# Two convolution channels moved to TensorE in a hybrid state-space, attention and mixture-of-experts block

## The chip, the cores and the metric

The kernel runs on one core of a Trainium2 chip. The metric is the device time of one launch in microseconds; the kernel before takes 6664.43 us (median of three runs). The engines of a core are named as the profile names them: PE (TensorE, matrix products), PEld (its weight loads), DVE (VectorE), ACT (ScalarE), POOL (GpSimd) and SP (SyncE, which issues the DMAs). Each engine works off its own list of instructions in order; semaphores tie the lists together.

## What is computed

Sixteen images of 192 channels and 32 x 32 pixels go through three residual branches. The change lies in the first one, whose core is:

```python
zxbcdt = useq @ in_proj_w.T                    # z: 384, xBC: 448, dt: 12 columns
dt = softplus(zxbcdt[..., 384 + 448:] + dt_bias)
xBC = conv3x3_depthwise(xBC, conv_w) + conv_b  # x: 384 channels, B: 32, C: 32
xBC = silu(xBC)
# chunks of 128 tokens, 12 heads of 32 channels
dA_cs = cumsum(dt * A)                         # within a chunk
att = (C @ B.T) * exp(dA_cs_i - dA_cs_j) * dt_j, lower triangle only
y = att @ x + exp(dA_cs) * (C @ state);  state = state * decay + B.T @ (decay_to_end * dt * x)
x1 = image + (layernorm(y + D * x) * z) @ out_proj_w.T
```

Attention with six heads and a layer of four experts (two of them chosen per token) follow, each with a layer norm ahead and a residual behind it.

## The kernel before

One image after the other passes `front`. Images 1 to 14 run in a loop on every engine, images 0 and 15 stand outside it as copies. The expert layer of image i is not computed in its own pass: its 48 units (`unit`: five products `up`, a Gelu pair on ACT, a subtraction on POOL for the low half, five products `down`) are spread over the pass of image i + 1, so the pass of image 0 has none. There is no scheduler: each engine's order is the order in which its function is written. `psum_plan` lists every use of a PSUM bank; a use waits until the use before it on the same bank was read by the engine named there.

The stage that the change touches opens each pass. PE projects the normalised image into seven tiles of 128 rows (ten products each, `five` twice): tiles 0 to 2 are the x channels, tile 3 (`G`) the B and C channels, tiles 4 to 6 are z. Units 0 to 11 of the image before are put between them: three after each of tiles 0, 1, 2 and 3; the last two `down` of each six (`finish`) come after tiles 2 and 4. ACT copies tiles 0 to 3 into one of two padded images (`x_pad`, tile m into slot m % 2), so tile 2 has to wait until tile 0 is convolved, and tile 3 for tile 1. DVE convolves the four tiles one after the other, nine operations each (L663, L665): 1024 elements for an x tile, 512 for B and C, which stand as two half images on 64 rows each. After tile 1, 2 and 3 it does one of the three parts of `time_steps` (softplus and dt * A), and it adds the expert outputs of the first six units (`add_outputs(0)`) after tile 1 and of the next six after tile 3. ACT's softplus needs an Exp (L1057) and a Ln (L1067); ACT loads a table whenever the function's set changes.

Then comes the chunk loop, eight laps. A lap transposes x (`xt`, L1271), forms the decays (L1321) from `da_rep`, which POOL fills, copies and transposes C and B (`c4`), forms the exponents `d` (L1338, three groups) from `ramp`, which POOL fills in 2 operations (L924), and the product of C and B (`cb`, L1343). ACT takes Exp of `d` into `att`, DVE multiplies `att` by `cb` (L706), and PE forms the output product `y` of the chunk before (L1352 to L1359). There is one `att`, so ACT's Exp of the next lap waits for `y`. POOL clears `state_bd` when the first `xt` is there, then fills `da_rep` and `ramp`. No expert unit stands in the chunk loop.

Of the kernel before, what the change touches and what calls it, by code (L numbers as in the profile page):

```python
# [7 lines left out]
P = 128  # L8
# [9 lines left out]
IMG = 32  # L18
TOK = IMG * IMG
CH = TOK // P  # L20
# [47 lines left out]

def psum_plan():
# [6 lines left out]
    for k, (m, n) in enumerate((m, n) for m in range(CONV_TILES + G) for n in range(HALVES)):  # L76
        add(("proj", m, n), k % 3, "act")
        if (m, n) == (1, HALVES - 1):
            add(("dt",), 3, "dve")
    add(("ends",), 2, "act")  # L80
    for c in range(CH + 1):
        if c < CH:
# [3 lines left out]
            for g in range(G):  # L86
                add(("d", c, g), (3, 6, 7)[g], "act")
            add(("cb", c), 4, "dve")
        if c > 0:
            add(("y", c - 1), 2, "dve")  # L90
    for c in range(CH):
# [48 lines left out]
DVE_STEPS = 106  # L140
# [9 lines left out]
def hybrid_block(nc, images, ins, out):  # L150
    ctx = ExitStack()
    with ctx:
# [68 lines left out]
        z_t = sb("z_t", [P, G, TOK], F32, ssm)  # L221
        xs_all = sb("xs", [P, G * TOK + HTOK], F32, ssm)
# [60 lines left out]
        def bank(name):  # L283
# [9 lines left out]
               "conv_done": CONV_TILES, "silu_done": CONV_TILES, "ramp_ready": 2 * CH, "rep_ready": CH, "sbd_ready": CH, "state_ready": CH - 1,  # L293
# [85 lines left out]
        def _(sp):  # L379
# [19 lines left out]

            def residual(it):  # L400
# [18 lines left out]
            load_means()  # L419
            residual(0)  # L420
# [17 lines left out]
        def _(dve):  # L438
# [139 lines left out]
            def front(it, experts, more):  # L578
# [76 lines left out]
                for m in range(CONV_TILES):  # L655
                    dve.wait_ge(reader(("proj", m, 1)), read(it, ("proj", m, 1)))
                    rows = IMG if m < G else IMG // 2
                    conv_sum = (xs[:, m] if m < G else bc_t).rearrange("p (a b) -> p a b", a=rows)
                    for t in range(9):
                        win = window(m, t // 3, t % 3, rows)  # L660
# [230 lines left out]
        def _(pool):  # L891
# [11 lines left out]
            def front(it, experts):  # L903
# [3 lines left out]
                p.memset(x_pad[:, :, PITCH * (PAD - 1):], 0.0).then_inc(S["pad_zero"], 1)  # L907
# [20 lines left out]
                pool.wait_ge(S["filled"], full(it, ("xt", 0))).then_inc(passed, 1)  # L928
                p.memset(state_bd[:], 0.0).then_inc(S["sbd_ready"], 1)
# [5 lines left out]
                make_ramp(0)  # L935
                repeat_da(1)
# [32 lines left out]
        def _(act):  # L969
# [30 lines left out]
            def front(it, experts, more):  # L1000
# [15 lines left out]
                def projected(m):  # L1016
                    for n in range(HALVES):
                        ps = bank(("proj", m, n))
                        if m == G:
                            grid = x_pad[:, m % 2, 0:PAD * PITCH].rearrange("p (a b) -> p a b", b=PITCH)  # L1020
# [5 lines left out]
                            if n == 1:  # L1026
                                s.activation(grid[rows, 1 + IMG // 2, :], grid[rows, PAD - 1, :], ACT.Copy)
# [600 lines left out]
```

## Time and profile before

| | |
|---|---|
| three runs, median (lowest to highest) | 6664.43 us (6661.04 to 6672.59) |
| the profiled execution, its own time | 6668.53 us |
| its span, first to last instruction | 6666.8 us |
| mean granted TensorE clock | 0.921 |
| PE busy | 5731.0 us (86%) |
| DVE busy | 4192.4 us (63%) |
| ACT busy | 3486.8 us (52%) |
| POOL busy | 1634.7 us (25%) |

Busy shares are means over stages that are limited by different engines. The rows below stand at their start time in microseconds from the start of the span, and nearly all belong to the opening stage of one pass, that of image 2, which begins at 859.6 us; the pass of image 3 begins its convolution at 1266.1 us.

### The profile page before, as it was taken

To read this page: it belongs to the slowest core of one execution; us is meant where nothing else is said; L and a number is where in the kernel's file an instruction comes from. 1 tells how busy PE (TensorE), PEld (TensorE's weight loads), DVE (VectorE), ACT (ScalarE), POOL (GpSimd) and SP (SyncE) were. 2 spreads that over 40 slices of the span, in tenths; PEclk is the share of its full clock that TensorE was granted. 3 is DMA by queue.
4 is the path that set the end of the run, shared out by engine and by line. 5 is a ranking of instruction groups with operands and counts; after the bars stand their busy time and mean duration, and the time that the engine had idled before them with its cause. 6 is when DMAs were issued, how large, how long until landed. Compare 5 with 4: busy or idle time off the path is not lost.

```text
span 6666.8 us, 103057 instructions
## 1 busy us (share of the span) xinstructions
PE 5731.0 (86%) x32848; PEld 3953.3 (59%) x32848; DVE 4192.4 (63%) x8213; ACT 3486.8 (52%) x6098; POOL 1634.7 (25%) x1268
## 2 busy tenths in 40 slices
PE   4788989888898888988889898898988889889899
PEld 3456556665656666565565666665656565666656
DVE  6566576665766657576665766657666576666652
ACT  2335555555555555555555455565555555555554
POOL 1013132231312213132231322313222131321314
PEclk8779989999898998989999899898989989899999
DMA  1000000000000000000000000000000000000000
GB/s 56 6 9 8 9 8 3 11 8 12 6 3 11 8 11 6 3 12 8 11 8 9 5 7 11 8 9 8 3 11 8 12 6 3 11 8 11 6 3 8
DMA packets 22844, 61.11 MB, mean 9 GB/s; under 512 B 4752, under 2 KB 5776, under 8 KB 22288
## 3 DMA queue, kind: packets, MB, share of 16 engines
q1 hardware_dynamic: 22288, 54.11, 2.8%
q8 instruction: 298, 4.88, 0.3%
q14 instruction: 258, 2.11, 0.1%
HBM read 41.52 MB, written 12.58 MB: 8 GB/s over the span
## 4 chain that ended last, share of the span: by engine, by line
PE 59%; DVE 17%; issue 10%; ACT 10%; POOL 2%; DMA 1%; ACTq 0%; SPq 0%; DVEq 0%; POOLq 0%
PE h_ps L1196 10%; PE front_ps L1196 8%; PE front_ps L1461 6%; DVE xs L665 6%; PE front_ps L1271 4%; PE front_ps L1445 4%; PE h_ps L1432 3%; PE front_ps L1474 3%; PE front_ps L1352 3%; PE front_ps L1355 2%; PE front_ps L1392 2%; PE y_ps L1233 2%; PE y_ps L1229 2%; PE y_ps L1234 2%; PE y_ps L1231 2%
## 5 line engine op out<-in xcount | busy, mean ns | idle before, releaser
L900 POOL TENSOR_TENSOR h_lo<-h_raw,h_hi 128x512 fp32r<-128x512 f32 x768 | 1082.2, 1414 | 4020.6 <-ACT h_hi L984 4020.6
L1196 PE MATMUL h_ps<-ffn_in,w 128*128 128x512 f32 x3840 | 1092.5, 419 | 85.0 <-ACT h_hi L984 48.5
L983 ACT ACTIVATE h_raw<-h_ps,b 128x512 f32<-128x512 f32 x768 | 529.0, 689 | 938.6 <-PE y_ps L1234 646.4
L1196 PEld LDWEIGHTS h_ps<-ffn_in,w 128*128 128x128 f32 x3840 | 728.1, 198 | 292.6 <-ACT h_hi L984 77.8
L1003 ACT ACTIVATE probs<-front_ps 128x512 f32<-128x512 f32 (+3 forms) x1152 | 506.1, 489 | 621.4 <-PE front_ps L1448 377.2
L783 DVE TENSOR_REDUCE mx<-h_ps 128x1 f32<-128x512 f32 (+1 forms) x960 | 494.3, 554 | 425.8 <-PE h_ps L1432 265.6
L665 DVE SCALAR_TENSOR_TENSOR xs<-x_pad,conv_w,xs 128x1024 f32<-128x1024 f32 (+1 forms) x512 | 714.7, 1396 | 18.2
L984 ACT ACTIVATE h_hi<-h_ps,b 128x512 fp32r<-128x512 f32 x768 | 523.8, 682 | 0.0
L1461 PE MATMUL front_ps<-probs,ones 128*32 128x512 f32 (+3 forms) x2304 | 509.8, 521 | 0.0
L1461 PE MATMUL front_ps<-probs,v_tok 128*32 128x512 f32 (+3 forms) x2304 | 509.8, 521 | 0.0
L1445 PEld LDWEIGHTS front_ps<-q_t,k_t 98*128 98x128 f32 x1152 | 223.3, 202 | 417.0 <-ACT probs L1003 254.7
L1445 PE MATMUL front_ps<-q_t,k_t 98*128 98x512 f32 (+3 forms) x1152 | 437.6, 437 | 21.0 <-ACT probs L1003 21.0
L1196 PE MATMUL front_ps<-x_hat,w_in 128*128 128x512 f32 x1120 | 332.9, 454 | 81.0 <-ACT acc L1003 59.2
L1229 PE MATMUL y_ps<-h_hi,w 128*128 128x512 f32 x768 | 316.1, 412 | 89.1 <-DVE acc L493 89.1
L1233 PE MATMUL y_ps<-h_lo,w 128*128 128x512 f32 x768 | 322.5, 420 | 67.5 <-POOL h_lo L900 67.1
L1432 PE MATMUL h_ps<-k_t,q_t 96*128 96x512 f32 (+1 forms) x960 | 339.4, 417 | 35.6 <-DVE k_t L776 17.5
L983 ACT ACT_TABLE_LOAD x181 | 232.2, 1283 | 204.9 <-PE h_ps L1196 203.9
L1196 PEld LDWEIGHTS front_ps<-x_hat,w_in 128*128 128x128 f32 x1120 | 247.5, 225 | 153.2 <-ACT acc L1003 59.2
L485 DVE SCALAR_TENSOR_TENSOR y_ps<-y_ps,b,gate_rows 128x512 f32<-128x512 f32 x256 | 181.4, 754 | 210.2 <-PE y_ps L1234 208.2
L1234 PE MATMUL y_ps<-h_lo,w 128*128 128x512 f32 x768 | 312.2, 406 | 0.0
L1231 PE MATMUL y_ps<-h_hi,w 128*128 128x512 f32 x768 | 309.0, 402 | 0.0
L1230 PE MATMUL y_ps<-h_hi,w 128*128 128x512 f32 x768 | 308.8, 402 | 0.0
(237 smaller groups left out, 11326.7 us busy)
## 6 DMA issues: line engine op xcount, KB each, us to landing
x_res<-x_tokens_dram SPq DMA_DIRECT2D x16, 768.0 KB, 4.2
x_raw<-x_dram SPq DMA_DIRECT2D x16, 512.0 KB, 4.0
x_raw<-x_dram SPq DMA_DIRECT2D x32, 256.0 KB, 5.0
out_dram<-acc SPq DMA_DIRECT2D x32, 256.0 KB, 2.3
group_mean<-group_mean_dram SPq DMA_DIRECT2D x16, 256.0 KB, 5.2
out_dram<-acc SPq DMA_DIRECT2D x32, 128.0 KB, 2.8
w_raw<-w_dram SPq DMA_DIRECT2D x4, 768.0 KB, 4.7
w_raw<-w_dram SPq DMA_DIRECT2D x4, 576.0 KB, 3.8
```

The costliest lines, as they stand in the source:

```text
L665: last = v.scalar_tensor_tensor(conv_sum, win, w, conv_sum, ALU.mult, ALU.add)
L783: v.reduce_max(mx[:, k:k + 1], bank(("max", h, k))[:, 0:n], AXX).then_inc(S["drained_dve"], 1)
L900: p.tensor_tensor(h_lo[:, u % 2, :], h_raw[:, u % 2, :], h_hi[:, u % 2, :].bitcast(F32), ALU.subtract).then_inc(S["h_lo_ready"], 1)
L983: s.activation(h_raw[:, u % 2, :], up_ps(u), ACT.Gelu, bias=b1[:, col:col + 1])
L984: s.activation(h_hi[:, u % 2, :], up_ps(u), ACT.Gelu, bias=b1[:, col:col + 1]).then_inc(S["h_hi_ready"], 1)
L1003: s.activation(dst, src, func, **kw).then_inc(S["drained_act"], 1)
L1196: last = mm(dst, l, r, start=start and i == 0, stop=stop and i == 4)
L1229: mm(y, w[:, 0:P], h_hi[:, h, :], start=ht == 0, stop=False)
L1233: mm(y, w[:, 0:P], h_lo[:, h, :], start=False, stop=ht == HT - 1)
L1432: last = mm(ps[:, 0:n], q_t[0:3 * AD, h % 2, tok(t)], k_t[0:3 * AD, h % 2, c0:c0 + n], start=True, stop=not diagonal)
L1445: last = mm(ps[:, 0:n], k_t[0:3 * AD + 2, h % 2, tok(t)], q_t[0:3 * AD + 2, h % 2, c0:c0 + n], start=True, stop=not diagonal)
L1461: last = mm(o[r:r + AD, :], w, probs[:, k % 4, 0:n], start=k < 3, stop=k in (4, 10, 11), skip_group_check=True)
```

## The change

The B and C tile is convolved by PE: nine products accumulate in one PSUM bank, each with a 128 x 128 diagonal matrix of one tap's weights as the stationary operand and a shifted window of a padded image as the moving one, all in fp32. The diagonals (`taps_bc`, 576 KB) are loaded for every image by a DMA of SP, into the part of `z_t` that the z tiles 5 and 6 fill later; the padded image of B and C lies behind them and is cleared by POOL. So `x_pad` holds only the three x tiles. ACT copies the sum out and applies Silu. On PE the order of the projections becomes 0, 1, 3, 2, 4, 5, 6, and the units stand three after tile 0, three after tile 1 and six after the nine products.

DVE does the three parts of `time_steps` inside the convolution of tiles 1 and 2. ACT takes Exp and Ln between the units. POOL fills `da_rep` and `ramp` of the first chunk before it waits for the first `xt`. In the second lap of the chunk loop PE forms the first `y` ahead of that lap's `d`.

```diff
+PROJECTIONS = (0, 1, G, 2, 4, 5, 6)
...
+        if (m, n) == (2, HALVES - 1):
+            add(("bc",), 3, "act")
...
+            def load_taps():
+                sp.dma_start(taps_bc, ins["taps_bc"]).then_inc(S["taps_in"], 16)
...
                 load_image(it + 1)
                 load_means()
+                sp.wait_ge(S["filled"], full(it, ("t2", CH - 1)))
+                load_taps()
...
-                for m in range(CONV_TILES):
+                for m in range(G):
...
+                        if (m, t) == (1, 2):
+                            time_steps(1)
+                        if (m, t) == (2, 1):
+                            time_steps(2)
+                        if (m, t) == (2, 6):
+                            time_steps(3)
                     last.then_inc(S["conv_done"], 1)
-                    if m > 0:
-                        time_steps(m)
...
+                p.memset(pad_bc, 0.0).then_inc(S["pad_zero"], 1)
...
-                pool.wait_ge(S["filled"], full(it, ("xt", 0))).then_inc(passed, 1)
-                p.memset(state_bd[:], 0.0).then_inc(S["sbd_ready"], 1)
...
                 make_ramp(0)
+                pool.wait_ge(S["filled"], full(it, ("xt", 0))).then_inc(passed, 1)
+                p.memset(state_bd[:], 0.0).then_inc(S["sbd_ready"], 1)
                 repeat_da(1)
...
+                    if m == 2:
+                        pe.wait_ge(S["taps_in"], at(it, "taps_in", 16))
+                        pe.wait_ge(reader(("proj", G, 1)), read(it, ("proj", G, 1)))
+                        pe.wait_ge(reader(before(("bc",))), freed(it, ("bc",)))
+                        for t in range(9):
+                            start = t // 3 * PITCH + t % 3
+                            win = pad_bc[:, start:start + IMG // 2 * PITCH].rearrange("p (a b) -> p a b", b=PITCH)[:, :, 0:IMG]
+                            last = mm(bank(("bc",)).rearrange("p (a b) -> p a b", a=IMG // 2), taps_bc[:, t, :], win, start=t == 0, stop=t == 8)
+                        last.then_inc(S["filled"], 1)
+                        if experts:
+                            for u in range(HT, 2 * HT):
+                                unit(it, u)
...
-                        pe.wait_ge(S["ramp_ready"], at(it, "ramp_ready", 2 * (c + 1)))
...
+                        if c != 1:
+                            exponent_sums(c)
...
                         last.then_inc(S["filled"], 1)
+                        if c == 1:
+                            exponent_sums(c)
```

PE, before: the rows behind the products of unit 5. L1196 into `front_ps` is a projection tile, into `h_ps` the `up` products of three units; L1229 to L1234 are one `down`.

```order
L1220 MATMUL h_ps<-gates_t,gate_pick 128x512
L1196 MATMUL front_ps<-x_hat,w_in 128x512 x10
...
L1196 MATMUL h_ps<-ffn_in,w 128x512 x15
L1229 MATMUL y_ps<-h_hi,w 128x512
L1230 MATMUL y_ps<-h_hi,w 128x512
L1231 MATMUL y_ps<-h_hi,w 128x512
L1233 MATMUL y_ps<-h_lo,w 128x512
L1234 MATMUL y_ps<-h_lo,w 128x512
L1196 MATMUL front_ps<-x_hat,w_in 128x512 x10
```

PE, after, at the same place (every line number is larger; L1216 is L1196 of before, L1249 to L1254 are L1229 to L1234):

```order
L1216 MATMUL front_ps<-x_hat,w_in 128x512 x10
L1336 MATMUL front_ps<-z_t 128x512 x9
L1216 MATMUL h_ps<-ffn_in,w 128x512 x15
L1249 MATMUL y_ps<-h_hi,w 128x512
L1250 MATMUL y_ps<-h_hi,w 128x512
L1251 MATMUL y_ps<-h_hi,w 128x512
L1253 MATMUL y_ps<-h_lo,w 128x512
L1254 MATMUL y_ps<-h_lo,w 128x512
```

The nine products of L1336 now stand between a projection tile and the three `up` of units 6 to 8, whose first `down` waits for DVE's `add_outputs(0)`.

ACT, before: the rows behind the Gelu of the last unit of this stage. L1038 is Silu, L1067 the Ln, `z_t` the copies of tiles 4 to 6, the last table load that of the Exp of the chunk loop.

```order
L1038 ACT_TABLE_LOAD
L1038 ACTIVATE xs<-xs,conv_b 128x1024 x2
L1003 ACTIVATE z_t<-front_ps 128x512 x6
L1067 ACT_TABLE_LOAD
L1067 ACTIVATE x<-x 128x96
L1038 ACT_TABLE_LOAD
L1038 ACTIVATE xs<-xs,conv_b 128x1024
L1038 ACTIVATE xs<-xs,conv_b 128x512
L1003 ACT_TABLE_LOAD
```

ACT, after, from the Ln (L1079) on; L1002 and L1003 are a unit's Gelu pair, L1058 is Silu.

```order
L1079 ACT_TABLE_LOAD
L1079 ACTIVATE x<-x 128x96
L1002 ACT_TABLE_LOAD
...
L1058 ACT_TABLE_LOAD
L1058 ACTIVATE xs<-xs,conv_b 128x1024 x2
L1058 ACTIVATE xs<-xs,conv_b 128x512
L1022 ACTIVATE z_t<-front_ps 128x512 x2
L1058 ACTIVATE xs<-xs,conv_b 128x1024
L1022 ACTIVATE z_t<-front_ps 128x512 x4
L1022 ACT_TABLE_LOAD
```

The Ln and two of its table loads went up between the units; one Silu, that of x tile 2, stands among the copies of z.

## Rows read from the trace of the kernel before

**Rows 1.** The page: busy time, one costly group (idle, releaser last), one DMA.

```profile
PE 5731.0 (86%) x32848; PEld 3953.3 (59%) x32848; DVE 4192.4 (63%) x8213; ACT 3486.8 (52%) x6098; POOL 1634.7 (25%) x1268
...
L1229 PE MATMUL y_ps<-h_hi,w 128*128 128x512 f32 x768 | 316.1, 412 | 89.1 <-DVE acc L493 89.1
...
w_raw<-w_dram SPq DMA_DIRECT2D x4, 576.0 KB, 3.8
```

**Rows 2.** Timeline of DVE, image 2: start, duration, line, work [idle before, releaser].

```profile
860.36 13.26 DVE L665 SCALAR_TENSOR_TENSOR xs<-x_pad,conv_w,xs 128x1024 f32<-128x1024 f32 x8
...
874.32 15.11 DVE L665 SCALAR_TENSOR_TENSOR xs<-x_pad,conv_w,xs 128x1024 f32<-128x1024 f32 x8
...
908.04 0.49 DVE L663 TENSOR_SCALAR xs<-x_pad,conv_w 128x512 f32<-128x512 f32 x1
908.56 7.18 DVE L665 SCALAR_TENSOR_TENSOR xs<-x_pad,conv_w,xs 128x512 f32<-128x512 f32 x8
919.39 0.26 DVE L645 TENSOR_TENSOR dt_t<-dt_t,x 128x96 f32<-128x96 f32 x1 [3.65 <-ACT x L1067]
...
931.83 1.89 DVE L706 TENSOR_TENSOR att<-att,h_ps 128x512 f32<-128x512 f32 x3
```

**Rows 3.** Groups by line and shape, DVE, all images (count, busy us, mean ns).

```profile
L665 DVE SCALAR_TENSOR_TENSOR xs<-x_pad,conv_w,xs 128x1024 f32<-128x1024 f32 x384 | 604.9, 1575 | 13.7
...
L665 DVE SCALAR_TENSOR_TENSOR xs<-x_pad,conv_w,xs 128x512 f32<-128x512 f32 x128 | 109.8, 858 | 4.5
```

**Rows 4.** Timeline of PE, image 2, opening stage and first laps of the chunk loop.

```profile
877.25 2.59 PE L1196 MATMUL front_ps<-x_hat,w_in 128*128 128x512 f32 x10
...
893.12 0.77 PE L1229 MATMUL y_ps<-h_hi,w 128*128 128x512 f32 x1 [6.87 <-DVE acc L493]
...
895.39 3.92 PE L1196 MATMUL front_ps<-x_hat,w_in 128*128 128x512 f32 x10
...
904.61 1.44 PE L1196 MATMUL h_ps<-ffn_in,w 128*128 128x512 f32 x5 [0.65 <-ACT h_hi L984]
...
912.33 4.79 PE L1196 MATMUL front_ps<-x_hat,w_in 128*128 128x512 f32 x20
920.07 0.46 PE L1310 MATMUL front_ps<-da_t,strict 128*128 128x96 f32 x2 [2.94 <-DVE da_t L646]
922.56 0.90 PE L1271 MATMUL front_ps<-ident,xs 128*128 128x128 f32 x3 [2.03 <-ACT xs L1038]
924.62 1.62 PE L1321 MATMUL front_ps<-upper,x 128*128 128x128 f32 x6 [1.17 <-POOL x L916]
...
936.00 0.49 PE L1352 MATMUL front_ps<-c_dec,state_bd 128*128 128x128 f32 x2
...
938.49 0.55 PE L1271 MATMUL front_ps<-ident,xs 128*128 128x128 f32 x3
...
942.06 0.48 PE L1343 MATMUL h_ps<-x,xs 32*128 32x128 f32 x2 [0.17 <-ACT x L1003]
```

**Rows 5.** Busy time by window: length, busy us (count) by engine, granted clock, DMA.

```profile
917.10:931.80 14.70, 8.04 (x26) 5.66 (x26) 6.10 (x14) 9.33 (x13) 5.32 (x6) 0.68 0.01 1
```

**Rows 6.** Timeline of PE, image 2, attention: fp32 products, two records each.

```profile
1100.87 0.62 PE L1461 MATMUL front_ps<-probs,v_tok 128*32 128x512 f32 x1
...
1101.33 0.59 PE L1461 MATMUL front_ps<-probs,v_tok 128*32 128x512 f32 x1
```

**Rows 7.** Timeline of ACT, image 2.

```profile
900.40 1.28 ACT L1057 ACT_TABLE_LOAD   x1
...
902.00 1.28 ACT L983 ACT_TABLE_LOAD   x1
...
938.70 0.60 ACT L1003 ACTIVATE att<-front_ps 128x512 f32<-128x512 f32 x1 [4.62 <-PE front_ps L1359]
```

**Rows 8.** Timeline of POOL, image 2, after the first `xt`.

```profile
923.61 0.42 POOL L929 MEMSET state_bd<- 128x384 f32 x1 [13.14 <-PE front_ps L1271]
...
924.43 1.56 POOL L924 TENSOR_SCALAR_AFFINE_SELECT ramp<-da_hi 128x1536 fp32r<-128x1536 f32 x1
```

More of the change, by code:

```diff
@@ L85, in psum_plan @@
             add(("c4", c), 5, "act")
-            for g in range(G):
+            for g in range(G if c != 1 else 0):
                 add(("d", c, g), (3, 6, 7)[g], "act")
@@ L90, in psum_plan @@
             add(("y", c - 1), 2, "dve")
+        for g in range(G if c == 1 else 0):
+            add(("d", c, g), (3, 6, 7)[g], "act")
     for c in range(CH):
@@ L1035, in silu @@
                 def silu(m):
-                    act.wait_ge(S["conv_done"], at(it, "conv_done", m + 1))
+                    if m < G:
+                        act.wait_ge(S["conv_done"], at(it, "conv_done", m + 1))
+                    else:
+                        act.wait_ge(S["drained_act"], read(it, ("bc",)))
                     x = xs[:, m] if m < G else bc_t
@@ L1282, in front @@
                 pe.wait_ge(S["xhat_ready"], at(it, "xhat_ready", 1))
-                for m in range(CONV_TILES + G):
+                for m in PROJECTIONS:
                     col = m * P if m < CONV_TILES else W_Z + (m - CONV_TILES) * P
@@ L1299, in front @@
                             gates_across(it)
-                        if m == 2:
+                            for u in range(0, 3):
+                                unit(it, u)
+                        if m == 1:
+                            for u in range(3, HT):
+                                unit(it, u)
+                        if m == G:
                             finish(it, 0)
@@ L1303, in front @@
                             finish(it, 1)
-                        for u in range(3 * m, 3 * m + 3 if m < 4 else 0):
-                            unit(it, u)
+                    if m == 2:
[9 more added lines that the diff above has]
+                            for u in range(HT, 2 * HT):
+                                unit(it, u)
                 pe.wait_ge(S["da_ready"], at(it, "da_ready", 1))
@@ L1310, in front, with exponent_sums @@
                 mm(bank(("ends",))[:, 0:CH * NH], strict[:], da_t[:].rearrange("p c h -> p (c h)"), start=True, stop=True).then_inc(S["filled"], 1)
+                def exponent_sums(c):
+                    pe.wait_ge(S["ramp_ready"], at(it, "ramp_ready", 2 * (c + 1)))
+                    if experts and c == 0:
+                        pe.wait_ge(S["y_added"], prev(it, "y_added", 2))
+                    for g in range(G):
+                        pe.wait_ge(reader(before(("d", c, g))), freed(it, ("d", c, g)))
+                        for k in range(2):
+                            last = mm(bank(("d", c, g)), strict_r[:], ramp[:, k, g * HPG:(g + 1) * HPG, :], start=k == 0, stop=k == 1)
+                        last.then_inc(S["filled"], 1)
                 pe.wait_ge(S["silu_done"], at(it, "silu_done", CONV_TILES))
@@ L1331, in front @@
                                             ident[r:r + D_STATE, r:r + D_STATE]).then_inc(S["filled"], 1)
-                        pe.wait_ge(S["ramp_ready"], at(it, "ramp_ready", 2 * (c + 1)))
-                        if experts and c == 0:
-                            pe.wait_ge(S["y_added"], prev(it, "y_added", 2))
-                        for g in range(G):
-                            pe.wait_ge(reader(before(("d", c, g))), freed(it, ("d", c, g)))
-                            for k in range(2):
-                                last = mm(bank(("d", c, g)), strict_r[:], ramp[:, k, g * HPG:(g + 1) * HPG, :], start=k == 0, stop=k == 1)
-                            last.then_inc(S["filled"], 1)
+                        if c != 1:
+                            exponent_sums(c)
                         if c > 0:
```

44 lines of the change are left out of this document (24 added, 20 removed).

## The prediction

> **What bounds the kernel now.** I read the page first: PE is busy for 86% of the span, DVE for 63%, ACT for 52% [rows 1]. Such means hide which engine is late in a stage, so I went on to one opening stage, that of image 2, in the timelines of DVE, PE and ACT. There DVE is late. From 859.6 us on its convolution runs without a gap: eight operations of tile 0, then of tile 1, end at 889.4 [rows 2]. Only then do `time_steps(1)` and `add_outputs(0)` come, and PE, which wants to begin the next `down`, has stood for 6.87 us when they are done [rows 4]. That is no accident of one image: the group of that product waits 89.1 us for DVE in all [rows 1], 5.9 us in each of the 15 passes that carry expert units. At the end of the stage the chain is DVE and ACT by turns: the B and C tile ends near 915.7, DVE waits 3.65 us for the Ln [rows 2], PE waits 2.94 us for `da_t`, 2.03 us for the last Silu, 1.17 us for `da_rep` [rows 4]. PE also pays for standing: behind the long wait ten projection products take 3.92 us, where later 20 take 4.79 [rows 4], and in the window from 917.1 to 931.8 the granted clock is 0.68, so that about two thirds of it are at 1.2 and one third at 2.4 GHz [rows 5].
>
> **The change, part by part.** I walk along PE from 877.25, where it begins projection 2 (after the change 3), to the first `xt` at 922.56 [rows 4]: 45.3 us now.
>
> What PE has to do there afterwards: five projection tiles (50 products), six `up` (30), eight `down` (40) and one gate row, 121 products. At 4.79 / 20 = 0.24 us each [rows 4] that is 29.0 us; their number does not change. New are nine fp32 products of 512 columns. No row shows one with a 128-wide stationary. The nearest are the attention's fp32 products of 512 columns with 32-wide ones: two records, the second 0.46 us behind the first [rows 6], so 0.92 us each, and 9 x 0.92 = 8.3 us. The lower bound is four passes at the 0.24 us of a single-pass product less its overlap, about 0.85 us each or 7.7; the upper, at full clock, is half of 1.62 / 3 us (three fp32 products of 128 columns at half clock [rows 4]) times four, 1.08 us each or 9.7. I take 8.3. At half clock the last row gives 2.16 us each, 19.4 in all.
>
> ACT's Exp and the copy of the sum stand ahead of unit 6's Gelu, so a table load comes behind that unit's `up`. Now the same detour runs from the load at 902.00 to the PE product that it frees at 904.61 [rows 4, 7], 2.6 us; one more `up` of 1.2 us covers part, and 1.4 us of PE wait remain. The Ln between units 9 and 10 costs ACT two loads and 0.3 us, 2.9 us [rows 7]; unit 9's Gelu should be over 1.1 us before unit 10's `up`, and the gate row that wants unit 10's Gelu has three more PE steps ahead of it, so I put this at nothing (if that cover is gone, 2 us).
>
> DVE falls off the path. 0.49 + 7.18 us go [rows 2], in the mean of all passes 8 x 0.86 us plus the first operation [rows 3]. Tile 1 and `add_outputs(0)` end near 891, and the `down` that waits for them comes only at 897.7, behind the nine products and three `up`. Tile 2, with the two other parts of `time_steps`, ends at about 908 (24 operations at 1.575 us in the mean [rows 3], their three first ones and some 6 us of the rest from 859.6). Its Silu stands in ACT's list among the z copies at 912, 4 us later. So `da_t` and every Silu are there when PE has its last z tile. POOL's `da_rep` and `ramp`, now not behind the first `xt`, too.
>
> The sum: 29.0 + 8.3 + 1.4 + 0.5 for the small product at 920.07 [rows 4] is 39.2 us, against 45.3. **First term: -6.1 us.**
>
> The head of the chunk loop, first `xt` at 922.56 to DVE's first product with `att` at 931.83 [rows 2, 4], takes 9.3 us now. POOL begins `state_bd` at 923.61 and the ramp at 924.43 [rows 8], so PE waits, and at the lower clock. The same PE work, a lap later at full clock, runs from 938.49 to the `cb` product at 942.06, 0.4 us long [rows 4]: 4.0 us; with DVE's masking of `cb`, 4.8. ACT's last z copy, the Exp's table load and three `att` groups run beside that and end about with it. **Second term: -4.5 us**; -1.5 if PE comes there at the lower clock.
>
> In lap 1, from that point to ACT's Exp of the second `d` at 938.70 [rows 7], 6.9 us pass, since three groups of `d` stand between `cb`'s operands and `y`. Afterwards: 1.9 us of DVE's product [rows 2], 0.5 for `cb`, 2.5 for `y` (936.00 to 938.49 [rows 4]), 0.6 for the first group of `d`, 0.2 to ACT, 5.7 us; ACT's next two groups wait for PE and give 0.1 back. **Third term: -1.1 us.** POOL has the second ramp ready, as it begins it when the first `d` is done, 3.1 us of work against 5.
>
> No cost lands elsewhere. SP's new wait (for the last `t2`) stands ahead of the load and of the second output store; that store waits for the last expert output, which comes after, so it is not held. The load has the size of one that lands in 3.8 us [rows 1], and over 40 us until its use. POOL's clearing of 596 more elements runs while PE still finishes the pass before. Later stages hang on this one's end alone, none begins at a fixed time, and their expert units are the same.
>
> Image 0 has no expert units: there PE waits with the nine products until DVE has read the dt bank, and ACT's order is as serial as before. I count it at zero, 5 us either way.
>
> Together -6.1 - 4.5 - 1.1 = -11.7 us in each of 15 passes, -176 us. The profiled execution took 6668.5 us, 4 over the median 6664.4; the saving is taken off the median: **6488 us**.
>
> One rule of the Trainium skill speaks against the Ln and Exp between the units. In the trace a table load and the Exp behind it are over in 1.60 us, from 900.40 to the next load at 902.00 [rows 7], and nothing else stands between. The page "ScalarE: Activation LUTs", section "What ACT_TABLE_LOAD costs", gives about 1283 ns for the load, as here, and about 1380 ns more for a drain at each switch, which these rows do not contain. By that rule unit 6's Gelu, the Ln detour and the Exp ahead of the chunk loop would each come 1.4 to 2.8 us later: a rival, priced below.
>
> **The rivals.**
> (a) PE's new wait drops the clock. When unit 6's Gelu is late by 1.4 us or more, PE stands just before six units. The long wait of 6.87 us was followed by 0.39 us a product in place of 0.24 [rows 4]. If 30 products ran so, 4.6 us of each pass would go back: -7.1 x 15 = -107, 6557 us. Against it: the wait is a fifth of that one, and PE has had dense work for 30 us before it.
> (b) The drain of the rule above does exist in this order: about 1.4 us at unit 6, 2.3 at the gate row after the Ln, 1.4 at the head's Exp, together 5.1, so -6.6 x 15 = -99, 6565 us. The rows of ACT speak against it.
> (c) More is gained: the products cost 7.7 us, the Gelu wait hides behind the copy of the sum, and PE stays at 2.4 GHz from the stage's start through the loop: -13.5 x 15 = -203, 6462 us.
> (d) Slower than before: the nine products, with a strided moving operand and weights that change each time, run at half clock (19.4 us), and PE stays there for the 90 products behind them (0.15 us each, 13.5): -11.7 + 11.1 + 13.5 = +12.9 x 15, 6857 us. It decides from 8.3 + 11.7 = 20 us on for the nine, 2.2 us each, if nothing else is slow. Against it: no product of 512 columns in the trace comes near this, and PE comes to them without a wait.
>
> **How the numbers follow.** Forecast 0.70, (a) 0.13, (b) 0.03, (c) 0.08, (d) 0.03; 0.03 remain for no change, if DVE and PE turn out to be tied by something that I have not seen. The forecast's own spread, from 9.7 us for the products and 1.5 us less in the head to (c), is 6462 to 6530. Taking in (a) and (b) but not (d), the range is 6460 to 6560. A difference of 0.2%, 13 us, is about what measurements of this kernel can tell from none: faster 0.94, within 0.2% 0.03, slower 0.03.
>
> **What would show it.** Right: PE's wait of 6.87 us for `acc` gone; the nine products 0.85 to 1.1 us apart at full clock; one wait of 1 to 2 us ahead of unit 8's `up`; first `xt` about 57 us after the convolution's start in place of 63; head under 5.5 us; the period from image to image at 394 to 395 us in place of 406.5. Wrong: products over 1.2 us apart, PE waiting for `acc`, `da_t` or a Silu in spite of the new order, or a granted clock below 0.9 between the nine products and the first laps.

## The result and the profile after

The changed kernel takes 6589.4 us (median of 4 runs, 6573.4 to 6594.2), against 6665.9 for the kernel before in the same comparison: a ratio of 0.9886, interval 0.9874 to 0.9899. The direction is as forecast, but 76 us were gained where the forecast had 176, and 6589 lies above its range of 6460 to 6560.

The page of the changed kernel: busy time, the product that had waited for `acc`, the load of the taps.

```profile
PE 5799.4 (88%) x33136; PEld 3971.3 (60%) x33136; DVE 4025.7 (61%) x8069; ACT 3479.6 (53%) x6097; POOL 1671.0 (25%) x1284
...
L1249 PE MATMUL y_ps<-h_hi,w 128*128 128x512 f32 x768 | 310.2, 404 | 0.0
...
z_t<-taps_bc_dram SPq DMA_DIRECT2D x16, 576.0 KB, 3.7
```

The 89.1 us of waiting for `acc` [rows 1] are gone: 0.0. So the main wait that the forecast named was there and was removed. What follows on PE, in image 2 of the changed kernel (timeline: start, duration, line, work, idle before and its releaser):

```profile
882.25 7.89 PE L1336 MATMUL front_ps<-z_t 128*128 128x512 f32 x18
...
894.07 1.44 PE L1216 MATMUL h_ps<-ffn_in,w 128*128 128x512 f32 x5 [1.61 <-ACT h_hi L1003]
...
905.11 0.50 PE L1240 MATMUL h_ps<-gates_t,gate_pick 64*128 64x512 f32 x1 [0.94 <-ACT h_hi L1003]
...
914.97 0.36 PE L1345 MATMUL front_ps<-da_t,strict 128*128 128x96 f32 x2
915.16 0.49 PE L1291 MATMUL front_ps<-ident,xs 128*128 128x128 f32 x3
...
921.82 0.48 PE L1383 MATMUL h_ps<-x,xs 32*128 32x128 f32 x2 [0.73 <-DVE att L724]
...
923.78 0.80 PE L1392 MATMUL front_ps<-c_dec,state_bd 128*128 128x128 f32 x2
...
925.41 1.22 PE L1354 MATMUL front_ps<-ramp,strict_r 128*128 128x512 f32 x2
...
931.23 0.73 PE L1354 MATMUL front_ps<-ramp,strict_r 128*128 128x512 f32 x2 [1.76 <-POOL ramp L943]
```

The nine products (18 records) begin at 882.25, and the next product begins at 889.58: 7.3 us, 0.81 each. Two waits for ACT remain, 1.61 us for Gelu's table and 0.94 us for the logarithm's detour. The waits for `da_t`, Silu and `da_rep` [rows 4] are gone. Then comes what no term of the forecast had: in lap 2 (laps count from 0) PE waits 1.76 us for POOL's third ramp. ACT (the two table loads around the logarithm, then the first Exp of laps 1 and 2), POOL's third ramp, and DVE:

```profile
900.90 1.28 ACT L1079 ACT_TABLE_LOAD   x1
...
902.49 1.28 ACT L1002 ACT_TABLE_LOAD   x1
...
926.67 0.60 ACT L1022 ACTIVATE att<-front_ps 128x512 f32<-128x512 f32 x1 [5.24 <-PE front_ps L1354]
...
935.95 0.60 ACT L1022 ACTIVATE att<-front_ps 128x512 f32<-128x512 f32 x1 [5.68 <-PE front_ps L1399]
```

```profile
928.05 1.55 POOL L943 TENSOR_SCALAR_AFFINE_SELECT ramp<-da_hi 128x1536 fp32r<-128x1536 f32 x1 [5.43 <-PE y_ps L1354]
929.55 1.55 POOL L943 TENSOR_SCALAR_AFFINE_SELECT ramp<-da_lo 128x1536 fp32r<-128x1536 f32 x1
```

```profile
910.60 1.42 DVE L500 SCALAR_TENSOR_TENSOR y_ps<-y_ps,b,gate_rows 128x512 f32<-128x512 f32 x2 [4.41 <-PE y_ps L1254]
...
919.81 1.88 DVE L724 TENSOR_TENSOR att<-att,h_ps 128x512 f32<-128x512 f32 x3
```

DVE now waits for PE (4.41 us ahead of `add_outputs(1)`), so it has left the path. On ACT, 9.28 us lie between the Exp of lap 1 and that of lap 2 (926.67 to 935.95). Before it was 6.47, one lap of the chunk loop, from 938.70 [rows 7] to this row:

```profile
945.17 0.60 ACT L1003 ACTIVATE att<-front_ps 128x512 f32<-128x512 f32 x1 [3.17 <-PE front_ps L1359]
```

To see what an image gains, I cut images at five of DVE's rows. An image begins where `gates_t` is written. The opening stage ends where `state` is cleared (first `xt`), the head at the first product with `att`. The laps reach to the layer norm's first row, and the start of attention runs from the cast of `q_t` to the first reciprocal `o_rec`. An image ends at the next `gates_t`. Views of windows: stretch, length, busy us (count) of PE, PEld, DVE, ACT, POOL, granted clock, DMA share and GB/s. An image of the kernel before (opening, head, laps, start of attention, last stretch):

```profile
2077.72:2142.24 64.52, 49.99 (x208) 37.84 (x206) 59.03 (x56) 36.64 (x54) 20.80 (x12) 0.91 0.00 1
2142.24:2150.53 8.29, 6.70 (x20) 4.89 (x21) 2.58 (x7) 3.03 (x7) 5.36 (x6) 0.50 0.01 2
2150.53:2209.36 58.83, 51.09 (x446) 35.02 (x444) 35.74 (x90) 26.64 (x68) 23.65 (x21) 0.94 0.03 8
...
2253.10:2308.48 55.38, 50.00 (x276) 33.70 (x275) 34.99 (x61) 26.40 (x49) 13.07 (x10) 0.94 0.03 8
...
2434.28:2483.85 49.57, 38.48 (x205) 31.86 (x206) 32.56 (x87) 23.76 (x36) 8.54 (x9) 0.86 0.14 36
```

The changed kernel, first the opening, head and laps of an image of 399.45 us, then the same and the two later stretches of one of 406.06 us:

```profile
2062.02:2120.86 58.84, 54.33 (x226) 39.27 (x224) 47.82 (x48) 35.52 (x53) 26.45 (x15) 1.00 0.00 1
2120.86:2124.93 4.07, 4.00 (x22) 3.04 (x23) 2.18 (x6) 3.71 (x8) 1.62 (x3) 1.00 0.01 2
2124.93:2186.68 61.75, 52.02 (x445) 35.54 (x443) 35.90 (x90) 26.74 (x68) 23.91 (x21) 0.92 0.03 8
```

```profile
1256.50:1316.67 60.17, 55.90 (x226) 40.41 (x224) 46.91 (x47) 35.52 (x53) 25.73 (x15) 0.97 0.00 1
...
1320.74:1384.95 64.21, 54.48 (x445) 37.11 (x443) 35.97 (x90) 26.86 (x68) 23.92 (x21) 0.86 0.03 8
...
1428.62:1485.45 56.83, 51.47 (x276) 34.09 (x275) 35.45 (x61) 26.44 (x49) 13.09 (x10) 0.91 0.03 8
...
1612.38:1662.56 50.18, 40.88 (x205) 33.87 (x206) 32.53 (x87) 23.75 (x36) 9.03 (x10) 0.79 0.18 48
```

In the first, opening and head are 5.68 and 4.22 us shorter than before, the laps 2.92 us longer, and the rest is equal within 0.4 us: 399.45 against 406.13. In the second the same instructions meet the lower clock in the opening, in the laps and in later stages, and it is as long as an image before. Of the 15 images that carry expert units, 4 are of the second kind.

### The profile page after: what moved, and what is told of

The parts are those of the page before. It is cut to its first block, busy times and chain, and to the rows that moved or that the text cites. A ratio compares the mean times of both kernels' runs of the same rounds, so it can differ in the third digit from the quotient of the medians.

```text
span 6592.5 us, 103426 instructions
## 1 busy us (share of the span) xinstructions
PE 5799.4 (88%) x33136; PEld 3971.3 (60%) x33136; DVE 4025.7 (61%) x8069; ACT 3479.6 (53%) x6097; POOL 1671.0 (25%) x1284
## 4 chain that ended last, share of the span: by engine, by line
PE 65%; issue 12%; DVE 11%; ACT 9%; DMA 1%; POOL 1%; ACTq 0%; SPq 0%; DVEq 0%; POOLq 0%
PE h_ps L1216 12%; PE front_ps L1216 8%; PE front_ps L1503 6%; PE front_ps L1291 4%; PE front_ps L1487 4%; PE h_ps L1474 3%; PE front_ps L1516 3%; PE front_ps L1392 3%; PE front_ps L1395 2%; PE y_ps L1253 2%; PE y_ps L1254 2%; PE front_ps L1434 2%; PE y_ps L1249 2%; PE y_ps L1250 2%; PE y_ps L1251 2%
## 5 line engine op out<-in xcount | busy, mean ns | idle before, releaser
L918 POOL TENSOR_TENSOR h_lo<-h_raw,h_hi 128x512 fp32r<-128x512 f32 x768 | 1107.2, 1446 | 4017.2 <-ACT h_hi L1003 4016.4
L1216 PE MATMUL h_ps<-ffn_in,w 128*128 128x512 f32 x3840 | 1094.3, 419 | 94.2 <-ACT h_hi L1003 57.7
L1002 ACT ACTIVATE h_raw<-h_ps,b 128x512 f32<-128x512 f32 x768 | 528.5, 688 | 779.6 <-PE y_ps L1254 531.8
L1216 PEld LDWEIGHTS h_ps<-ffn_in,w 128*128 128x128 f32 x3840 | 726.2, 197 | 301.6 <-ACT h_hi L1003 80.3
L679 DVE SCALAR_TENSOR_TENSOR xs<-x_pad,conv_w,xs 128x1024 f32<-128x1024 f32 x384 | 588.1, 1532 | 12.5
L1003 ACT ACTIVATE h_hi<-h_ps,b 128x512 fp32r<-128x512 f32 x768 | 524.1, 682 | 0.0
L1216 PE MATMUL front_ps<-x_hat,w_in 128*128 128x512 f32 x1120 | 310.5, 430 | 71.5 <-ACT acc L1022 57.6
L1022 ACT ACTIVATE att<-front_ps 128x512 f32<-128x512 f32 x128 | 76.5, 597 | 442.9 <-PE front_ps L1399 354.8
L1249 PE MATMUL y_ps<-h_hi,w 128*128 128x512 f32 x768 | 310.2, 404 | 0.0
L1216 PEld LDWEIGHTS front_ps<-x_hat,w_in 128*128 128x128 f32 x1120 | 226.6, 207 | 138.4 <-ACT acc L1022 58.1
L1254 PE MATMUL y_ps<-h_lo,w 128*128 128x512 f32 x768 | 308.1, 401 | 0.0
L1251 PE MATMUL y_ps<-h_hi,w 128*128 128x512 f32 x768 | 305.1, 397 | 0.0
```

The source lines that it names most:

```text
L679: last = v.scalar_tensor_tensor(conv_sum, win, w, conv_sum, ALU.mult, ALU.add)
L918: p.tensor_tensor(h_lo[:, u % 2, :], h_raw[:, u % 2, :], h_hi[:, u % 2, :].bitcast(F32), ALU.subtract).then_inc(S["h_lo_ready"], 1)
L1002: s.activation(h_raw[:, u % 2, :], up_ps(u), ACT.Gelu, bias=b1[:, col:col + 1])
L1003: s.activation(h_hi[:, u % 2, :], up_ps(u), ACT.Gelu, bias=b1[:, col:col + 1]).then_inc(S["h_hi_ready"], 1)
L1022: s.activation(dst, src, func, **kw).then_inc(S["drained_act"], 1)
L1216: last = mm(dst, l, r, start=start and i == 0, stop=stop and i == 4)
```

## The experiments

Three theories stood after the result. R: the second `d`, now behind y(0), delays POOL's third ramp and costs a few us in each image's laps. C: stretches at half clock (1.2 GHz) take the gain back, wherever they come from. P: the products on PE, or the two moves ahead of the loop, are worth less than forecast. Each run has its own comparison with the kernel before (medians 6663 to 6671). The lengths are those of all images but the first and the last in the one execution that was traced, which can lie off the median: it took 6594 us in the changed kernel, 6576 in e2 and 6491 in e7. e2 and e4 leave part of the computation out, and serve for timing alone.

| run | edit | us, median (range) | ratio, interval | images, us (how many) |
|---|---|---|---|---|
| changed kernel | | 6589.4 (6573.4 to 6594.2) | 0.9886, 0.9874 to 0.9899 | 399.4 (9), 406.0 (4) |
| e1 | second `d` back | 6560.7 (6558.3 to 6574.5) | 0.9846, 0.9828 to 0.9863 | 399.3 (12), 396.6 (1) |
| e2 | third ramp filled short (part of chunk 2 left out) | 6580.6 (6576.3 to 6598.9) | 0.9879, 0.9859 to 0.9898 | 399.7 (7), 401.4 to 402.5 (6) |
| e3 | kernel before, second `d` late | 6836.1 (6832.0 to 6842.0) | 1.0251, 1.0234 to 1.0268 | 419.8 (9), 412.8 to 416.5 (4) |
| e10 | e7, second `d` late | 6510.6 (6503.9 to 6515.3) | 0.9768, 0.9752 to 0.9785 | 395.9 (13) |
| e9 | the convolution alone | 6673.5 (6666.4 to 6696.4) | 1.0021, 1.0009 to 1.0033 | 409.4 (7), 406.4 (6) |
| e5 | e1, POOL's order back | 6608.2 (6605.8 to 6613.6) | 0.9913, 0.9897 to 0.993 | 406.2 (7), 399.3 (6) |
| e6 | e1, logarithm back | 6636.1 (6627.5 to 6644.9) | 0.9957, 0.994 to 0.9973 | 403.0 (7), 405.9 (5), 412.7 (1) |
| e4 | one product for nine (eight taps left out) | 6513.9 (6499.8 to 6549.2) | 0.9778, 0.9741 to 0.9815 | 392.6 (6), 395.8 to 402.5 (7) |
| e8b | e1, four products more | 6605.4 (6580.9 to 6612.4) | 0.9896, 0.987 to 0.9921 | 399.5 (6), 402.8 (3), 409.3 (4) |
| e7 | e1, both waits on ACT off | 6466.3 (6455.9 to 6490.8) | 0.9689, 0.9673 to 0.9705 | 392.5 (9), 399.3 (4) |

### The second `d` back in its place (e1)

```diff
-                        if c != 1:
-                            exponent_sums(c)
+                        exponent_sums(c)
...
-                        if c == 1:
-                            exponent_sums(c)
```

> The changed kernel with the exponent products of lap 1 back ahead of the first output product, all else kept. Theory R (the one ramp buffer): with them behind y, POOL starts the third ramp 4 us later than it could, and lap 2 gives back 2.8 us; putting them back costs lap 1 0.5 us and removes PE's wait for the ramp in lap 2, so 2 to 2.5 us less per pass, 6550 to 6560 us, and the Exp of lap 2 begins 6.5 us after that of lap 1 in place of 9.3. Theory C (the lost time is half clock that PE's short waits bring on, wherever they stand): no more than 1 us per pass, about 6575 to 6590. The forecast's third term taken as it stood: 1.1 us per pass more, 6605 us.

Measured 6560.7, 28.7 us under the changed kernel, and just above the 6550 to 6560 of theory R. The late `d` is therefore a loss, not the gain of the third term. An image of e1, laps, start of attention, last two stretches:

```profile
2110.46:2169.40 58.94, 50.34 (x445) 34.30 (x443) 35.74 (x91) 26.62 (x68) 23.93 (x21) 0.94 0.03 9
...
2213.06:2269.89 56.83, 51.47 (x276) 34.10 (x275) 35.44 (x61) 26.42 (x49) 13.08 (x10) 0.91 0.03 8
...
2376.58:2396.74 20.16, 18.46 (x110) 11.01 (x109) 3.24 (x6) 11.45 (x21) 3.73 (x3) 0.94 0.01 2
2396.74:2446.86 50.12, 41.07 (x205) 33.96 (x206) 32.55 (x87) 23.73 (x36) 9.01 (x10) 0.79 0.18 48
```

The laps are back at 58.94 us, and no image of 406 is left. But an image is 399.26 us, as the short ones of the changed kernel: what the laps give, later stages take back. The start of attention is 1.45 us longer than in the kernel before, the stretch of attention before its end 1.05 (20.16 against 19.11), the last stretch 0.55, with the same instructions at a lower granted clock. R is right on the laps: no wait for the third ramp is left, and lap 2 is back at 6.47 us. Of C it bears out that a stage's gain does not arrive whole. One wait comes back with the old order, 1.20 us of PE for the second ramp in lap 1.

### The third ramp filled short (e2)

```diff
-                        p.affine_select(out=ramp[:, k], in_=part_of[:, c, :].unsqueeze(2).to_broadcast([P, NH, P]),
+                        w = 8 if (c, k) == (2, 1) else P
+                        p.affine_select(out=ramp[:, k, :, 0:w], in_=part_of[:, c, :].unsqueeze(2).to_broadcast([P, NH, w]),
```

> The changed kernel in which POOL's second operation for the third ramp (chunk 2, low half) fills 8 of 128 columns per head; the rest of that half is left as it was, so part of the computation of chunk 2 is left out. Theory R: the fill falls from 3.1 to about 1.7 us, PE's wait of 1.76 us in lap 2 shrinks to 0.3, about 1.4 us less per pass, some 6568 us. Theory C: nothing moves beyond 5 us, 6585 to 6594.

6580.6 lies between the two expectations. PE in lap 2 of one of its images:

```profile
2124.08 0.73 PE L1355 MATMUL front_ps<-ramp,strict_r 128*128 128x512 f32 x2 [0.56 <-POOL ramp L944]
```

PE waits 0.56 us for that ramp, in place of 1.76, and from the Exp of lap 1 to that of lap 2 ACT takes 8.03 us in this image, in place of 9.28: it is shorter by about as much as the wait. It stays 1.56 us over its 6.47, 0.56 of it this wait, so the wait is only a part of the loss. The whole kernel gained 9 us by the medians, with ranges that overlap, so alone the run does not decide.

### The late `d` alone, on the kernel before (e3), and on the best version (e10)

```diff
-            for g in range(G):
+            for g in range(G if c != 1 else 0):
                 add(("d", c, g), (3, 6, 7)[g], "act")
...
+        for g in range(G if c == 1 else 0):
+            add(("d", c, g), (3, 6, 7)[g], "act")
...
+                        if c == 1:
+                            exponent_sums(c)
```

> The kernel before with one part of the change alone: in lap 1 the exponent products stand behind the first output product. The forecast's third term: 1.1 us less in each of 16 passes, 6648 us. Theory R: lap 1 gains 1 us, lap 2 waits for the ramp and loses 2.8, so 1.5 to 2 us more per pass, 6690 to 6700 us.

> The version with the logarithm behind the exponential and Gelu's table early (6466), with the second d product behind y(0) as in the changed kernel. Theory A, the late d costs what it costs in the changed kernel, some 3 us in the stretch from the first att to the end of the chunk loop and some images a step longer: 6490 to 6515. Theory B, the late d costs only where an image has too much half clock elsewhere: 6466 to 6475.

e3 takes 6836 us, 166 more than the kernel before, far beyond what any theory expected. PE in lap 2 of one of its images, the wait and a product of `y` behind it:

```profile
2211.36 0.74 PE L1321 MATMUL front_ps<-ramp,strict_r 128*128 128x512 f32 x2 [1.76 <-POOL ramp L926]
...
2214.19 0.80 PE L1359 MATMUL front_ps<-c_dec,state_bd 128*128 128x128 f32 x2
```

The wait is the same 1.76 us. But behind it the pair of products of `y` takes 0.80 us, where it takes 0.49 at full clock [rows 4]. In an image of 419.95 us the laps are 69.5 us, against 58.8 at a granted clock of 0.94:

```profile
945.12:1014.66 69.54, 60.81 (x446) 41.46 (x444) 35.84 (x91) 26.62 (x68) 23.60 (x21) 0.77 0.03 9
```

On e7 the same edit costs 44 us, its laps are 61.6 in place of 58.2 in most images, and all images are 395.9 us where most were 392.5. So the late `d` costs 29, 44 and 166 us on three kernels. In the laps it costs 2.8 us an image on the first, 3.4 on the second, and 10.7 on the third, where the lower clock goes with it; why the clock falls so much further there is not shown. Theory A of e10 (6490 to 6515) was met.

### The parts of the change (e9, e5, e6)

e9 has the convolution on PE, but POOL's order, the logarithm and the second `d` as before. e5 and e6 undo one of the moves on top of e1, with these edits (e9 has both). With the logarithm go DVE's third part of `time_steps` and the Silu of tile 2:

```diff
+                pool.wait_ge(S["filled"], full(it, ("xt", 0))).then_inc(passed, 1)
+                p.memset(state_bd[:], 0.0).then_inc(S["sbd_ready"], 1)
                 pool.wait_ge(S["da_ready"], at(it, "da_ready", 1)).then_inc(passed, 1)
...
-                act.wait_ge(S["dt_one"], at(it, "dt_one", 1))
-                s.activation(dt_tmp[:, 3], dt_tmp[:, 2], ACT.Ln).then_inc(S["dt_log"], 1)
...
                 projected(6)
+                act.wait_ge(S["dt_one"], at(it, "dt_one", 1))
+                s.activation(dt_tmp[:, 3], dt_tmp[:, 2], ACT.Ln).then_inc(S["dt_log"], 1)
+                silu(2)
```

> The kernel before with the B and C convolution on TensorE and nothing else moved on POOL, in the logarithm or among the d products (all three moves undone). Theory A, the convolution alone brings little, because behind it the path to the chunk loop is the logarithm, Silu of tile 2 and POOL's fill, as they stand at the end of the opening stage: 6640 to 6670 against some 6665 for the kernel before. Theory B, the convolution carries the gain of the opening stage and the moves little: 6570 to 6610. Theory C, the sum of the two single undoings on 6561, 47 and 75: 6683.

The convolution alone brings nothing: 6673, ratio 1.0021, between the upper end of theory A (6670) and theory C (6683), too close to choose between them. DVE and PE of an image of e9:

```profile
2131.54 0.26 DVE L658 TENSOR_TENSOR dt_t<-dt_t,x 128x96 f32<-128x96 f32 x1 [12.55 <-ACT x L1085]
```

```profile
2132.22 0.74 PE L1341 MATMUL front_ps<-da_t,strict 128*128 128x96 f32 x2 [2.94 <-DVE da_t L659]
...
2134.09 0.90 PE L1287 MATMUL front_ps<-ident,xs 128*128 128x128 f32 x3 [1.14 <-ACT xs L1056]
...
2136.16 1.62 PE L1363 MATMUL front_ps<-upper,x 128*128 128x128 f32 x6 [1.17 <-POOL x L933]
```

DVE is done early and stands 12.55 us for the logarithm, which still waits behind the z copies. PE then pays the same 2.94 us for `da_t` as before [rows 4], comes to the loop at half clock, and its head is 8.23 us as before. With DVE off the path, the logarithm's place in ACT's list was the next bound, and it stood at almost the same time.

> The changed kernel with the second d back in its old place, and POOL's order of before: it waits for the first x transposes, clears state_bd, copies da, and only then fills the first ramp (the second term of the forecast undone). Theory A, the terms add up: the head of the chunk loop goes from 4.1 back to 8.3 us, 4.2 us for each of 15 images on 6561 (the run with only the second d put back), 6624 (6615 to 6635). Theory B, an image takes one of a few lengths whose steps the runs so far put at some 6.8 us (392.6, 399.3, 406.1): the images are 399.3 or 406.1 and not 403.5, so either near 6561 or near 6660, or a mixture of the two lengths with few in between. Theory C, the ramp's early start is worth nothing: 6561.

> The changed kernel with the second d back in its old place, and the logarithm back behind the z copies, its two DVE steps with it (behind tile 2's convolution). Silu of tile 2 and the first ramp come later by it. Theory A, the terms add up: xt 4 us later less 0.9 us of Gelu wait that goes, and the head of the chunk loop 4 to 5 us longer since the ramp can begin only behind the logarithm: 8 us for each of 15 images on 6561, 6680 (6660 to 6700). Theory B, lengths in steps: images of 406.1 or 412.8 us, 6663 or 6760 or between by a mixture. Theory C, the logarithm could have stayed: 6561 or below.

By the medians POOL's order is worth 48 us to e1 (6608) and the logarithm's place 75 us (6636); the kernel before differs by 6 us between the two comparisons. The head of an image of e5, the opening stage and the head of one of e6:

```profile
1716.10:1724.18 8.08, 5.40 (x21) 3.82 (x22) 2.85 (x6) 4.14 (x8) 5.35 (x6) 0.79 0.01 3
```

```profile
2064.26:2127.65 63.39, 55.75 (x228) 40.18 (x227) 49.63 (x47) 36.98 (x54) 26.04 (x15) 0.97 0.00 1
2127.65:2133.81 6.16, 6.16 (x20) 4.39 (x20) 2.87 (x8) 2.98 (x7) 3.00 (x4) 0.50 0.01 1
```

In e5 the opening stays at 58.8 or 60.2 us and the head is back at 8.1 to 8.3; in e6 the opening is back at 63.4 or 64.7 and the head is 6.0 to 6.2. So the first term needs the logarithm's move, and the second needs POOL's order and in part the logarithm's. For the whole kernel each move is worth less than the sum of theory A (63 and 119 us); that far theory P holds. e5 has just the lengths of its theory B, 399.3 and 406.1; in e6 most images are 403.0 us, which neither theory had. In e5 an image with a head of 8.08 us is 399.41 us long, as one of e1 with 4.07: its laps are at 57.8 us and its later stages take the shorter form of the kernel before.

### The products' price (e4, e8b)

```diff
-                        for t in range(9):
+                        for t in (4,):
...
-                            last = mm(bank(("bc",)).rearrange("p (a b) -> p a b", a=IMG // 2), taps_bc[:, t, :], win, start=t == 0, stop=t == 8)
+                            last = mm(bank(("bc",)).rearrange("p (a b) -> p a b", a=IMG // 2), taps_bc[:, t, :], win, start=True, stop=True)
```

> The changed kernel with the middle tap's product alone in place of nine (the other eight taps of B and C are left out). If PE's list sets the length of the opening stage, eight products at 0.81 us go from the path: 6.5 us per pass, about 6490 us. If DVE or ACT had become the bound of the stage, less than 2 us per pass, above 6560 us.

```diff
-                        for t in range(9):
+                        for i, t in enumerate((0, 1, 2, 3, 0, 1, 2, 3, 4, 5, 6, 7, 8)):
...
-                            last = mm(bank(("bc",)).rearrange("p (a b) -> p a b", a=IMG // 2), taps_bc[:, t, :], win, start=t == 0, stop=t == 8)
+                            last = mm(bank(("bc",)).rearrange("p (a b) -> p a b", a=IMG // 2), taps_bc[:, t, :], win, start=t == 0, stop=i in (3, 12))
```

> The second d back in its old place, and four of the nine products issued twice (13 instead of 9; the first four are summed once for nothing and begun again). By the trace a product takes TensorE 0.81 to 0.88 us, so 3.3 to 3.5 us more in each image's opening stage, full clock. Theory A, the terms add up: 15 x 3.4 on 6561, 6612 (6605 to 6620), every image at 402.7 us. Theory B, lengths in steps: images at 399.3 or at 406.1 us and few at 402.7. Theory C, TensorE has slack in this stage: 6561.

Eight products fewer: 75 us under the changed kernel, where the sum had some 100; the opening is 53.7 us where it was 58.8 (images at full clock). Four more: 45 us over e1, the opening 61.8 where it was 58.8, 3.0 us. PE therefore sets the length of the opening stage, and a product costs it 0.64 to 0.75 us there. Two whole images of e8b:

```profile
1643.10:2052.61 409.51, 367.70 (x2081) 251.60 (x2080) 249.60 (x501) 218.50 (x382) 102.51 (x80) 0.93 0.03 10
2052.61:2452.02 399.41, 357.27 (x2081) 244.54 (x2080) 249.37 (x502) 218.43 (x382) 102.37 (x80) 0.96 0.04 10
```

The same program, 10 us apart, and the second, with four products more, is as long as an image of e1. The median, 6605, lies at the lower end of theory A (6605 to 6620), but as a mixture: 402.7, which A wanted for all images, has 3 of 13. The images gather at few lengths, as theory B had it, yet the long ones are at 409.3 and not at its 406.1.

### Both waits on ACT taken away (e7)

```diff
                     last.then_inc(S["conv_done"], 1)
+                    if m == 1:
+                        time_steps(2)
...
-                        if (m, t) == (2, 1):
-                            time_steps(2)
...
+                act.wait_ge(S["dt_one"], at(it, "dt_one", 1))
+                s.activation(dt_tmp[:, 3], dt_tmp[:, 2], ACT.Ln).then_inc(S["dt_log"], 1)
+                if experts:
+                    s.activation(early[:], b1[:, 0:1], ACT.Gelu)
                 out_of(("bc",), bc_t, bank(("bc",)))
-                for u in second[:4]:
+                for u in second:
                     gelu(it, u)
-                act.wait_ge(S["dt_one"], at(it, "dt_one", 1))
-                s.activation(dt_tmp[:, 3], dt_tmp[:, 2], ACT.Ln).then_inc(S["dt_log"], 1)
-                for u in second[4:]:
-                    gelu(it, u)
```

> The second d back in its old place; ScalarE's logarithm right behind the exponential, while TensorE does the nine products (its DVE step moved ahead of the first expert output), and a Gelu of one column behind it, so that Gelu's table is in place when the products are copied out. It takes away two waits of TensorE on ScalarE that the trace shows in an image, 1.61 us ahead of the second up of the second block and 0.94 us ahead of the gate row, less the part of the first that is the copy and two Gelus themselves (0.3 to 0.6). Theory A, the terms add up: 2.0 to 2.5 us for each of 15 images on 6561, 6526 (6520 to 6535). Theory B, lengths in steps: images stay at 399.3 us or some fall to 392.5, 6460 to 6561, and the stretch from convolution to xt is 2 us shorter all the same, with the 2 us given back at a lower clock later.

ACT and PE of an image of e7:

```profile
2866.52 1.28 ACT L1077 ACT_TABLE_LOAD   x1
2867.81 0.20 ACT L1077 ACTIVATE early<-b 128x1 f32<-128x1 f32 x1
2870.07 0.60 ACT L1021 ACTIVATE xs<-front_ps 128x512 f32<-128x512 f32 x1 [2.06 <-PE front_ps L1335]
```

```profile
2872.67 1.45 PE L1215 MATMUL h_ps<-ffn_in,w 128*128 128x512 f32 x5 [0.36 <-ACT h_hi L1002]
```

ACT loads Gelu's table while PE does the products and still stands 2.06 us before the sum comes. PE's 1.61 us wait is down to 0.36, the 0.94 gone, and the opening 55.9 us where e1 had 58.8, in images at full clock: 2.9 us, of which these two waits are 2.2. This is the fastest version of the study: 6466 us, ratio 0.9689, faster than both kernels. It gained 94 us on e1, where the sum by theory A was at most 38, near the low end of theory B. In the traced execution 9 of 13 images fell by 6.8 us to 392.5, more than the 2.9 us that the opening lost, as their laps and later stages also ran at a higher granted clock.

## Why the prediction was wrong

**What was right.** DVE was the bound, and its wait fell away (89.1 us to 0.0). The products cost 0.81 us each in place of 0.92, just under the lower bound of 0.85. The Gelu wait of 1.4 us came as 1.61. The Ln detour was put at nothing and showed 0.94. The opening stage lost 5.7 us where the first term had 6.1, the head 4.2 where the second had 4.5, in the short images. e9, e5 and e6 show that the moves belong to the two terms: without them the convolution's 6 us do not come out. No run has the moves without the convolution.

**Rivals.** (a) fell in its place: behind the 1.61 us wait an `up` of five products takes 1.44 us as the one at 904.61 in [rows 4], and the opening's granted clock is 1.00 in the short images; the clock falls later, in the laps. (b) fell: from the load at 900.90 to the one at 902.49 lie 1.59 us, a load of 1.28 and the logarithm, with no room for a drain. The Trainium skill, page "ScalarE: Activation LUTs", section "What ACT_TABLE_LOAD costs", has some 1380 ns for it at each switch; these rows contain none of it. (c) was half right: the clock stays full through opening and head, but not through the loop. (d) fell by the 7.3 us of the nine products, where it had 19.4, and by e4 and e8b. The range was said to take in (b), at 6565, but ended at 6560; the measured time lies above both.

**The step that failed is the third term**, -1.1 us for the second `d` behind y(0). It looked at lap 1 alone, and said that POOL has the second ramp ready. That is so: PE does not wait for the second ramp. But the kernel has one `ramp` buffer, and POOL can begin the third ramp only when the second `d` has read it. By the rows PE goes on behind that `d` at 927.7; POOL begins at 928.05 and is done at 931.1; PE wants it at 929.47, when decay and `c4` are issued, and waits 1.76 us. In e1 `cb` and y(0) stand between the second `d` and the third and cover the fill. The time from ACT's Exp of lap 1 to that of lap 2 shows the sum: 1.0 us of `d` behind the first Exp, which e1 has ahead of it, and 1.76 us of wait make 2.8, and it went from 6.47 to 9.28. In lap 1 nothing came in: 6.86 us from DVE's `att` to ACT's Exp, as the 6.87 before. There it was the clock, for PE was at half clock for part of `y` and for `d` (1.22 us for a group that takes 0.73). e4 has the same order, and its images of 392.5 us run this place at full clock. PE waits as long for DVE just ahead of it there, 0.74 us where the changed kernel has 0.73, so that wait alone does not bring the clock down. The two stretches, DVE's `att` to the Exp of lap 1 and from there to the Exp of lap 2, in such an image of e4, and the first of them in the changed kernel:

```profile
2086.89:2092.57 5.68, 4.94 (x53) 3.47 (x52) 4.09 (x10) 0.80 (x3) 2.79 (x3) 1.00 0.00 0
2092.57:2101.54 8.97, 7.21 (x64) 5.06 (x63) 4.29 (x11) 3.24 (x10) 6.39 (x5) 1.00 0.01 2
```

```profile
919.81:926.67 6.86, 6.13 (x53) 4.30 (x52) 4.57 (x12) 0.80 (x2) 2.80 (x3) 0.79 0.00 0
```

At full clock lap 1 comes as the term had it, 5.68 us for 5.7, and the lap behind it takes 8.97 in place of 6.47. So the move loses 1.3 us an image even where the clock holds. With the clock as it was, the term is +2.9 in place of -1.1.

**What the forecast left out** is the clock behind the loop. It held that later stages hang on this one's end alone. Four images of the changed kernel run their laps and later stages at a lower granted clock and are 6.6 us longer, and in e1 the later stages take back 3.05 us of nearly every image (1.45, 1.05 and 0.55).

**The account** by stages, from 176 us: 0.7 x 15 = 10 for the first two terms (9.9 in place of 10.6), 4.0 x 15 = 60 for the third, 4 x 6.6 = 26 for the long images, 4 for the first image (its stage ends later; the convolution of the second begins at 455.5, 451.8 before). 176 - 100 = 76, the difference of the medians (the two traced executions differ by 74). The first and last of the 15 images do not fit the pattern (401.4 and 385.1 us, 407.2 and 395.9 before), so that it comes out to the microsecond is luck. e1, without the late `d`, should have gained 9.9 x 15 = 149 and gained 110; the 3.05 us that attention and the last stretch take back in an image, 46 in all, are about the difference. By e1 the late `d` costs the whole kernel 28.7 us where the forecast had 16.5 as gained: 45 of the 100 us. Most of the rest goes with the lower clock of the later stages.

**What stays open.** Why the clock is lower in one image's laps and not in the next one's, with the same instructions, is not shown by any run. The Trainium skill, page "TensorE: Matmul & The Clock Gate", section "What's actually happening", says that the window in which the clock gate watches TensorE runs free and does not begin anew with a kernel; that would let a stage's share at the lower clock hang on when it begins. The two images of e8b fit this, but no run here tests it. A second ramp buffer, which should take the third term's wait away, was not tried.

## What to carry to other kernels

When a step is moved behind another, follow its buffer one turn further: the next filling of a single buffer begins when the moved step has read it, and the price shows one lap after the one that was shortened. When the late engine is taken off the path, ask at once what ends next. Here it was one logarithm in ACT's list and the place of the first ramp in POOL's: the large edit alone was worth nothing (e9), and with both small moves 110 us (e1). An engine that idles ahead of a needed function can load its table then: an activation of one column, with the logarithm beside it, took 2.9 us off each opening stage.

## What the runs showed of the hardware

Savings and costs on PE did not add up along an image. Over versions with nearly the same work, image lengths gathered at a few values, near 392.5, 395.9, 399.4, 402.8, 406.1, 409.4, 412.8, 416.4 and 419.8 us, with few between them (e2 has most, at 401.4 to 402.5): 3.0 us more of products left 6 of 13 images as they were, 2.9 us less took 6.8 off 9 of 13, and the late `d`, which costs an image 1.3 us where the clock holds, cost 29, 44 or 166 us in all. In the stages compared it was the granted clock that differed, not the number of instructions (the start of attention: 55.38 us at 0.94 and 56.83 at 0.91, about 275 products each). So a forecast from full-clock rows needs a spread of several us per pass on either side, by an estimate from these steps 6.8 x 15 = 100 us here, even where each of its terms is right.
